# Every 64th gathered tile of a graph network fetched row by row from SyncE

## The diff under test

Of every 8th chunk from chunk 15 on (15, 23, ..., 199: 24 chunks a layer) GpSimd leaves the last tile out. SyncE reads that tile's 128 entries of `src` into one partition (`src_row`), loads them eight at a time into registers, and issues one DMA a row into the tile `landed`, in two halves of 64 rows. ScalarE copies each half into the ring, and VectorE waits for the copies. SyncE no longer issues the flag and edge loads: ScalarE does, at the end of each of its steps, the flags of chunk k in step k of layer 0, flags and edges of chunk k+1 in step k of layer 1.

```diff
+AIDED = [k for k in range(2 * NZ - 1, NCH - 2, NZ)]
+HW = P // 2
...
-            run_steps(sp, 0, lambda m, u: load_flags(layers[0], m, u))
-
+            def list_rows(L, i):
+
+                first = HALF + AIDED[0] * CH + 3 * P
+                sp.dma_start(src_row[:, :],
+                             src[ds(i * (NZ * CH) + first, P)].rearrange("(a e) -> a e", a=1)).then_inc(L["row_list"], 16)
+
+            def fetch_rows(L, tab, w, i):
+
+                sp.wait_ge(L["row_list"], i * 16 + 16)
+                for half, done in enumerate(("rows_low", "rows_high")):
+                    if not isinstance(i, int):
+                        sp.wait_ge(L["rows_kept"], 2 * i + half - 1)
+                    apart(sp)
+                    for lo in range(half * HW, (half + 1) * HW, 8):
+                        _, at_ = nc.values_load_multi_w_load_instructions(
+                            src_row[0:1, lo:lo + 8], engines=[sp.engine], min_val=0, max_val=N - 1,
+                            skip_runtime_bounds_check_because="src holds node numbers")
+                        for p in range(8):
+                            sp.dma_start(landed[lo + p:lo + p + 1, 0:w], tab[ds(at_[p], 1), :]).then_inc(L[done], 16)
+
+            def help_gather(L, tab, w):
+
+                list_rows(L, 0)
+                fetch_rows(L, tab, w, 0)
+                with sp.Fori(1, len(AIDED)) as i:
+                    list_rows(L, i)
+                    fetch_rows(L, tab, w, i)
+
+            sp.wait_ge(s_xtd, 32)
+            help_gather(layers[0], xtab, XW)
...
-            sp.wait_ge(s_sdst_edge, NCH * SPC)
-            run_steps(sp, 0, load_edges)
-
+            sp.wait_ge(layers[0]["h_stored"], 16 * NG)
+            help_gather(layers[1], htab, D)
...
-                    for s in whole_slots(k // UNROLL, k):
+                    for s in whole_slots(k // UNROLL, k)[:SPC - aided(k)]:
...
+            def keep_rows(L, m, u, zz, w, freed):
+
+                for lag, half, done in ((-2, 0, "rows_low"), (1, 1, "rows_high")):
+                    k, _, _, _, _ = lagged(m, u, lag)
+                    if (u - lag) % NZ == NZ - 1 and (not isinstance(m, int) or aided(k)):
+                        i = m - 1 if half == 0 else m - 2
+                        act.wait_ge(L[done], (i + 1) * (16 * HW))
+                        act.wait_ge(freed, k - NZ + 1)
+                        act.activation(zz[NZ - 1][half * HW:(half + 1) * HW, SPC - 1, 0:w], landed[half * HW:(half + 1) * HW, 0:w],
+                                       ACT.Copy).then_inc(L["rows_kept"], 1)
...
+                keep_rows(L, m, u, z0, XW, L["sum_done"])
...
+                load_flags(L, m, u, 0)
...
+                keep_rows(L, m, u, z1, D, s_sum_h_eh)
...
-
-            run_steps(act, 5, step1)
+                load_edges(m, u, -1)
+
+            act.wait_ge(s_sdst_edge, NCH * SPC)
+            load_edges(0, 0, 0)
+            run_steps(act, 5, step1, ahead=3)
...
+                    dve.wait_ge(L[f"z_loaded_{z8}"], n8 * (16 * (SPC - 1)) + 16 * SPC)
+                    if late(m, n8):
+                        dve.wait_ge(L["rows_kept"], 2 * n8)
```

More of the change, by code:

```diff
@@ L51, in late, with run_steps @@
     return not isinstance(m, int) or count > 0
-def run_steps(eng, lags, step):
+def run_steps(eng, lags, step, ahead=0):
     total = NCH + lags
-    loops = (NCH - HEAD) // UNROLL
+    loops = (NCH - HEAD - ahead) // UNROLL
     for s in range(HEAD):
@@ L80, with aided @@
 assert HEAD + (NCH - HEAD) // UNROLL * UNROLL <= (E - HALF) // CH
+def aided(k):
+    return k in AIDED
 class Chain:
@@ L149, in gnn_kernel @@
         join = sb("join", [P, 8])
+        landed = sb("landed", [P, XW])
+        src_row = sb("src_row", [1, P], i32)
         zring = sb("zring", [P, NZ * SPC * XW])
-        NF = 10752 - 4 * SPC * XW
+        NF = 10560 - 4 * SPC * XW
         arena = sb("arena", [P, NF])
@@ L279, in gnn_kernel @@
             "onehot_ready", "sum_done", "acc_done", "merged_0", "merged", "n_product", "sum_ready", "rows_done",
-            "dve_epi", "centred", "squared", "var_ready", "std_ready", "join_product", "join_done", "join_ready", "join_exp")
+            "dve_epi", "centred", "squared", "var_ready", "std_ready", "join_product", "join_done", "join_ready", "join_exp", "rows_low", "rows_high", "rows_kept", "row_list")
         own = (("xn_ready", "prodT", "prodTs", "w2_product", "x1_ready", "x1_kept", "x1T", "x1Ts", "h_product", "hl_product",
@@ L555, in exp_fac, with load_flags @@
                                    scale=-1.0).then_inc(L["fac_ready"], 1)
+            def load_flags(L, m, u, lag):
+                k, s4, n4, _, _ = lagged(m, u, lag)
+                if live(m, k):
+                    if late(m, n4):
+                        act.wait_ge(L["max_done"], k - 3)
+                    for h in range(2):
+                        part = negd[ds(h * HALF + k * CH, CH)].rearrange("(a e) -> a e", a=1)
+                        act.dma_start(neg[s4][h * D:(h + 1) * D, 0:CH], part.to_broadcast([D, CH])).then_inc(L[f"neg_loaded_{s4}"], 16)
@@ new lines, in load_edges @@
+            def load_edges(m, u, lag):
+                load_flags(layers[1], m, u, lag)
+                k, s4, n4, _, _ = lagged(m, u, lag)
+                if live(m, k):
+                    if late(m, n4):
+                        act.wait_ge(s_edge_turned, k - 3)
+                    by_half = ed[s4].rearrange("p (i h c) -> p i h c", i=TPC, h=2)
+                    for h in range(2):
+                        left = E - HALF - k * CH if h and isinstance(m, int) else CH
+                        whole, rest = min(max(left, 0), CH) // P, min(max(left, 0), CH) % P
+                        if whole:
+                            act.dma_start(by_half[:, 0:whole, h, :], edge_attr[ds(h * HALF + k * CH, whole * P), :].rearrange(
+                                "(i p) c -> p i c", p=P)).then_inc(s_edge_loaded[s4], 16)
+                        if rest:
+                            act.dma_start(by_half[0:rest, whole, h, :], edge_attr[E - rest:E, :]).then_inc(s_edge_loaded[s4], 16)
@@ L984, in _, with rows_landed @@
             dve.wait_ge(s_cont, 16)
+            def rows_landed(L, m, k, z8, n8):
+                if z8 < NZ - 1:
+                    dve.wait_ge(L[f"z_loaded_{z8}"], n8 * (16 * SPC) + 16 * len(whole_slots(m, k)))
+                else:
+                    dve.wait_ge(L[f"z_loaded_{z8}"], n8 * (16 * (SPC - 1)) + 16 * SPC)
+                    if late(m, n8):
+                        dve.wait_ge(L["rows_kept"], 2 * n8)
             def scans(L, m, u, lag, scores, forward):
@@ L1047, in step0 @@
                 if live(m, k):
-                    dve.wait_ge(L[f"z_loaded_{z8}"], n8 * (16 * SPC) + 16 * len(whole_slots(m, k)))
+                    rows_landed(L, m, k, z8, n8)
                     dve.wait_ge(s_sdst_edge, (k + 1) * SPC)
```

## The program it belongs to

```python
# layer 0
e = leaky_relu((s_src[src] + s_dst[dst] + bias) * scaling, 0.2)
exp_e = exp(e - segment_max(e, dst)[dst])
alpha = exp_e / (segment_sum(exp_e, dst)[dst] + 1e-09)
h_neigh = segment_sum((features @ W1.T + b1)[src] * alpha[:, None], dst)
x1 = layernorm(x + leaky_relu(x + h_neigh + (x * h_neigh) @ W2.T + b2, 0.2))
# layer 1
h, eh = x1 @ W_fc.T, edge_attr @ W_fcr.T
alpha = exp(eh - segment_max(eh, dst)[dst]); alpha = alpha / segment_sum(alpha, dst)[dst]
agg = segment_sum(alpha * (h[src] + eh), dst)
out = layernorm(x1 + relu(agg + h @ loop_W))
```

## Baseline

| | before |
|---|---|
| time, median of 3 | 4271.43 us |
| the profiled execution: its own time, its span | 4277.75 us, 4275.9 us |
| busy: TensorE, VectorE, ScalarE, GpSimd | 3039.4, 2447.9, 592.7, 3160.3 us |
| chain that ended last | GpSimd 72% (all but a little of it the gather), issue 23% |
| gathers of layer 0, first to last start | 35.5 to 2065.6 us |
| gathers of layer 1, first to last start | 2179.3 to 4197.8 us |
| GpSimd in the gather, idle before it, by "issue" | 982.5 us, 3222 times, longest 0.3 us |
| VectorE idle until a gather landed: layer 0, layer 1 | 165.8 us (132 times), 577.4 us (179 times) |
| granted TensorE clock, 200 to 2000 us and 2400 to 4100 us | 0.50 and 0.67 |

### Its profile

One profiled execution on the slowest core, in us unless ns is written; L12 is line 12 of the kernel. 1 busy time (PEld: TensorE's weight loads), 2 busy tenths in 40 slices (PEclk: granted clock), 3 DMA queues, 4 the chain that ended last, 5 costly groups with the idle time before them and its releaser, 6 DMA issues.

```text
span 4275.9 us, 61506 instructions
## 1 busy us (share of the span) xinstructions
PE 3039.4 (71%) x15384; PEld 2714.2 (63%) x15385; DVE 2447.9 (57%) x5289; ACT 592.7 (14%) x1493; POOL 3160.3 (74%) x3300
## 2 busy tenths in 40 slices
PE   4666666666666666666678878778778778878784
PEld 3666666666666566566667767667666667766663
DVE  6555555555555555555675555555555555555555
ACT  0000000000000000000121111111111111111111
POOL 7777777777777777777457777777777777777775
PEclk6555555555555555555576666766666666676765
DMA  5222222222222222222033333333333233333221
GB/s 141 41 42 41 41 41 40 41 41 40 42 40 41 41 41 41 40 41 41 15 70 67 65 67 67 64 67 67 64 67 67 64 67 67 64 67 67 64 62 23
DMA packets 402729, 232.19 MB, mean 54 GB/s; under 512 B 291875, under 2 KB 349956, under 8 KB 402053
## 3 DMA queue, kind: packets, MB, share of 16 engines
q0 software_dynamic: 103168, 107.50, 15.1%
q1 hardware_dynamic: 296694, 119.26, 10.9%
q10 hardware_dynamic: 2446, 1.76, 0.2%
HBM read 222.94 MB, written 5.30 MB: 53 GB/s over the span
## 4 chain that ended last, share of the span: by engine, by line
POOL 72%; issue 23%; DVE 2%; PE 1%; DMA 0%; ACT 0%; DVEq 0%; SPq 0%; POOLq 0%
POOL zring L472 72%; PE ps L774 0%; DVE arena L1269 0%; PE ps L715 0%; DVE small L1152 0%; DVE hh L899 0%; DMA big<-in_x_dram 0%; PE ps L879 0%; DVE small L1151 0%; POOL arena L486 0%; DVE arena L1132 0%; POOL arena L517 0%; DVEq L327 0%; DVE arena L1198 0%; DVE arena L1163 0%
## 5 line engine op out<-in xcount | busy, mean ns | idle before, releaser
L472 POOL DMA_INDIRECT zring<-xtab,srcT x1612 | 1539.7, 955 | 500.8 <-issue 491.2
L472 POOL DMA_INDIRECT zring<-htab,srcT x1612 | 1528.1, 948 | 512.0 <-issue 491.3
L715 PE MATMUL ps<-arena,big 128*128 128x32 f32 x3232 | 622.8, 362 | 234.7 <-DVE accB L1023 135.6
L715 PEld LDWEIGHTS ps<-arena,big 128*128 128x128 f32 x3232 | 600.7, 286 | 273.5 <-issue 273.5
L715 PE MATMUL ps<-arena,zring 128*65 128x32 f32 x3232 | 395.5, 297 | 340.1 <-issue 237.1
L735 PE MATMUL ps<-ident,arena 128*128 128x2 f32 x1616 | 377.2, 355 | 355.5 <-DVE arena L995 355.5
L715 PEld LDWEIGHTS ps<-arena,zring 128*65 128x65 f32 x3232 | 370.9, 229 | 397.0 <-issue 397.0
L735 PEld LDWEIGHTS ps<-ident,arena 128*128 128x128 f32 x1616 | 359.9, 328 | 382.5 <-DVE arena L995 335.5
L993 DVE TENSOR_TENSOR_SCAN ps<-neg,arena,ps 128x512 f32<-128x512 bf16 x402 | 518.0, 1289 | 52.5 <-issue 16.7
L995 DVE TENSOR_TENSOR_SCAN arena<-neg,ps 128x512 f32<-128x512 bf16 x404 | 493.1, 1220 | 13.8
L699 PEld LDWEIGHTS ps<-drop,pick 128*128 128x128 f32 x1616 | 374.0, 301 | 173.6 <-issue 173.6
(11 more groups left out here) (170 smaller groups left out, 2593.8 us busy)
## 6 DMA issues: line engine op xcount, KB each, us to landing
neg<-negd SPq DMA_DIRECT2D x808, 64.0 KB, 2.6
big<-in_edge_attr_dram SPq DMA_DIRECT2D x202, 128.0 KB, 2.7
zring<-xtab,srcT POOLq DMA_INDIRECT x1612, 2.5
zring<-htab,srcT POOLq DMA_INDIRECT x1612, 2.5
arena<-in_edge_attr_dram SPq DMA_DIRECT2D x200, 128.0 KB
big<-sdd SPq DMA_DIRECT2D x1, 3136.0 KB, 11.4
htab<-hh SPq DMA_DIRECT2D x7, 224.0 KB, 2.4
big<-in_x_dram SPq DMA_DIRECT2D x1, 1372.0 KB
```

The source lines that it names most:

```text
L472: g.indirect_dma_start(zz[k % NZ][:, s, 0:w], None, tab[:, :], bass.IndirectOffsetOnAxis(ap=srcT[:, k * SPC + s:k * SPC + s + 1], axis=0)) ...
L715: last = pe.matmul(bank(5 + s % 2, 0, NW)[0:rows_, :], lhs[b][:, s, 0:rows_], oh[s2][:, s, 0:NW], start=s < 2, stop=s >= SPC - 2)
```

## On the chip

Change in run time: +0.13%.

The changed kernel takes 4277.69 us (median of 22 runs, 4267.47 to 4291.32) against 4271.45 us (median of 22, 4268.51 to 4273.36) for the kernel before: ratio 1.0013, 95% interval 1.0008 to 1.0019. It is slower by 6 us, and its runs spread over 24 us where those of before spread over 5 us. Its profiled execution is one of its quickest, 4268.52 us with a span of 4265.7 us; that of before, at 4277.75 us, lay 6 us above its own median.

The account below looks back on a forecast made before the run. The prediction took GpSimd's gather to bound both layers: 48 x 1.25 = 60 us off 4271 gives 4211 us; with layer 1 giving only 10 to 20 of its 30 us it forecast 4226 us, range 4207 to 4380.

Parts of the forecast that it names:

- slow row fetches: SyncE, strongest way to slower: a row fetch costs 0.55 us, 46 periods grow by 10 us, near 4730 us; slower 0.28.
- the gather sets the pace: Both layers: GpSimd's gather paces them at 1.25 us a tile with issue, never held up by the ring buffer.
- 48 tiles at 1.25 us: Both layers: 24 of 1612 tiles taken from each layer's gather save 60 us if nothing else begins to bind.
- SyncE would need 67 us: SyncE, one aided tile: 128 x 0.4 + 16 x 0.8 + 3 us for the list, under 79 us.
- layer 0 would give its 30 us: Layer 0: nearly all of its 30 us gained; VectorE's wait for gathers, about 0.8 us a chunk, leaves room.
- a circle of about 10.1 us: Layer 1: ScalarE's loads, issued after the factor, land near 3021.7 us, transposes due 3021.1; loop closes in about 10.1 us.
- the relieved gather: Layer 1: the gather with its 24 tiles taken away would allow a mean of 9.86 us a chunk.
- 10 to 20 us of gain for layer 1: Layer 1: only about 10 to 20 us of its 30 us gained, because of ScalarE's loads.
- The slack that was to take up the delay: Layer 1, TensorE: 0.95 us of idle before the product at 3014.8 us takes up the delay of late loads.

## Afterwards

### Why the prediction was wrong

The main cause of the outcome: in layer 1 ScalarE asks for the edge rows of the next chunk at the end of its step, behind a product that TensorE can only do after the edge rows of the current chunk. That closes a circle of 10.08 us a chunk on average, longer than the 9.96 us a chunk at which layer 1 ran before behind the gather, so layer 1 grew instead of giving its 30 us, and its loss (44 us) ate up what layer 0 had gained (38 us). Both are from timed runs: with the row fetches in layer 0 alone the kernel took 38.1 us less than before, with the whole change 6.2 us more. The change forecast at 4226 us (faster) measured 4277.69 us, ratio 1.0013. With nothing altered but that these loads are issued two chunks ahead, the kernel took 4211.30 us beside 4273.92 us for the kernel before; with the moved loads alone, one chunk ahead and no row fetches, it took 4308.93 us. The measured time lies inside the range of 4207 to 4380 us, but by luck: the only way above the old time that the prediction priced was slow row fetches, and those did not come.

Point by point:

- That the gather sets the pace, and that 48 tiles at 1.25 us are worth 60 us: right. With loads two chunks ahead the row fetches took off 62.5 us (4273.78 without them, 4211.30 with them).
- That SyncE would need 67 us for each tile that it fetches, under the 79 us of a period: right. It took 66.4 us for the 128 rows, and some 3 us for the list; one row's DMA 0.225 us, one load of eight registers 0.78 us. The way to a slower kernel that the prediction called the strongest, a row fetch of 0.55 us and 4730 us, did not happen (and by its own sum such a tile takes 86 us, not 90).
- That layer 0 would give its 30 us: right in direction, and low. With the row fetches in layer 0 alone the kernel took 38.1 us less.
- That the loads of layer 1 would close a circle of about 10.1 us: this was the mechanism that decided, with nearly the right size, and **this is the step that failed, in the sum made from it.** The prediction set 10.1 us beside the 9.86 us of the relieved gather and still wrote down 10 to 20 us of gain for layer 1. But 202 chunks of 0.24 us are 48 us, more than the 30 us to be gained. Set beside the kernel before, at about 10.0 us a chunk, it is the same: a circle of 10.1 us gives no gain at all and loses 0.1 us in each of 202 chunks. Written out, its own numbers gave -30 for layer 0 and about +20 for layer 1, near 4261 us. Measured in the traces, VectorE took 22.4 us more from its first to its last use of gathered rows in layer 1, and 10.3 us more until the first; in the timed runs the moved loads alone cost 35 us.
- The size of 10.1 us is in part luck. The prediction doesn't add it up: its stations put the landing 10.6 us after the transposes before it, or 9.6 us with 0.95 us of idle time taken off. The loads went out earlier than it took: it let them wait for ScalarE's whole step, so that edge rows would land 5.7 us after ScalarE's release at 3016.03 us, where a turn of the changed kernel took 5.2 us (3091.13 to 3096.35). And the work back to the release took longer: 4.9 us from the transposes at 3011.13 us, 0.95 us of it idle, against 5.2 us with no idle time (3096.35 to 3101.58). The two errors went opposite ways. The release of before is this line:

```profile
3016.03 0.60 ACT L631 ACTIVATE big<-ps 128x512 f32<-128x512 f32 x1 [4.06 <-PE ps L867]
```

- The filling was left out, that is the time until layer 1's pipeline has its first chunks. Before, SyncE issued the loads of the first four chunks within 10 us (from 2177.2 us), while ScalarE ended layer 0; after, ScalarE asked for each chunk only when the last was in hand, and those of the first four took it 23 us (from 2139.8 us). VectorE first used gathered rows 28.5 us after the first gather in place of 18.2 us.
- The slack that was to take up the delay was misread. The prediction let 0.95 us of TensorE's idle time, a wait for VectorE, absorb a delay of some 0.6 us. The wait for edge rows came to 3.1 us in the turn from 3091.13 us and 2.8 us in the mean, while TensorE's wait for VectorE before that product fell from 159.2 us in the whole kernel to 1.1 us: once the consumers had fallen behind the gather, TensorE no longer waited for VectorE and was ready earlier, so the edge rows were the last to come in every step.
- The durations on the circle were taken at the clock of before. The eight products just before ScalarE's release (L867, now L920) took 1.16 us at a granted clock of 1.00 before; in the turn with the wait of 3.1 us they took 1.81 us, at a clock of 0.55 from the wait's end on. The mean of one over the kernel rose from 338 to 392 ns, while the 16 products just before the wait (L715, now L768) fell from 362 to 289 ns each. So the slow clock moved onto the work of the circle. That the wait did this, and how much of the 10.08 us it makes, is not shown: the turn before, with a wait of only 0.97 us, had its eight products in 2.00 us, no run holds the clock fixed, and the 11 of the changed kernel's 22 runs with a mean clock above 0.8 were no quicker than the 11 at about 0.6 (medians 4277.98 and 4274.58 us). The page's lines of these products, two of before and two of after:

```profile
L715 PE MATMUL ps<-arena,big 128*128 128x32 f32 x3232 | 622.8, 362 | 234.7 <-DVE accB L1023 135.6
L867 PE MATMUL ps<-WRd,big 128*128 128x128 f32 x1616 | 294.5, 338 | 159.9 <-DVE big L1251 159.2
L768 PE MATMUL ps<-arena,big 128*128 128x32 f32 x3232 | 425.0, 289 | 4.1 <-DVE accB L1085 3.8
L920 PE MATMUL ps<-WRd,big 128*128 128x128 f32 x1616 | 357.8, 392 | 1.1 <-DVE big L1313 1.1
```

The Trainium skill describes such an effect in "TensorE: Matmul & The Clock Gate", section "HAM oscillation — how this bites in real kernels": when a loop's matmuls are shorter than its wait for a DMA, TensorE's clock drops in the wait and the next matmuls start slow each time. The trace agrees in the drop, with 1.00 before the wait of 3.1 us and 0.55 after it, but not in the condition: TensorE was busy for 7.4 us of this turn, longer than the wait. The Trainium skill's "DMA: Bandwidth & Descriptors", section "Rules for kernel authors", says to issue a DMA early, compute, and wait on its semaphore late. Here one chunk of distance was not early enough (the edge rows came 2.5 us after the last issue had ended, and TensorE had then waited 3.1 us for them), and two were: 4277.69 us against 4211.30 us.

The share of busy time warned of nothing. GpSimd is busy 73% after and 74% before, and TensorE's share fell from 71% to 68% while it became part of what sets the pace.

### What to carry to other kernels

When a load moves to an engine that works in step with the pipeline, draw the circle it closes (issue, landing, first use, and back to what lets the engine issue again) and set its length beside the present period of the stage, not beside the one hoped for. If it is within some per cent of it, load one step further ahead. A ring buffer hides such a loss in the view of the producer: look at how far the last consumer ends behind the last producer (60 us after the change, 2.5 us before), and not at the producer's waits.

### What the runs showed of the hardware

A kernel whose pace is set by the gather repeats within 2.5 to 6.5 us (4210.02 to 4212.51 in 4 runs with row fetches and loads two chunks ahead, 4268.51 to 4273.36 in 22 runs before, 4271.77 to 4278.27 in 10 with only the loads moved, two chunks ahead), while the one whose circle holds a DMA's landing in every chunk spreads over 24 us in 22 runs (4267.47 to 4291.32); with the moved loads alone four runs already spread over 14 us. In the changed kernel a higher mean clock was no help: of its 22 runs, the 11 with a mean granted clock above 0.8 had a median of 4277.98 us, the 11 at about 0.6 one of 4274.58 us. Why this is so, and why the runs spread, has not been tested.

ScalarE's DMA issues run beside its activations: in the kernel after, one flag load was issued at 3091.48 us, in the middle of the activation that began at 3091.13, and the issues cost nothing measurable where nothing waited for their landing (4273.78 against 4273.92 us). The row DMAs of a tile take 128 x 0.225 = 29 us on SyncE's queue, but the tile took 66 us: the rest is address arithmetic in registers (two instructions of 0.037 us and one of 0.029 us a row, 13 us), 16 register loads of 0.78 us (12.5 us), and some 12 us of gaps.
